# Placing split attention probabilities directly, and moving the Q and K residues to GpSimd, in a gated cross-attention and expert kernel

## The chip, the cores and the metric

One core of a Trainium2 chip runs the whole program in one launch. The metric is the device time in microseconds from start to end of one execution. TensorE (PE) does the matrix products, VectorE (DVE), ScalarE (ACT) and GpSimd (POOL) the elementwise work, SyncE (SP) issues most transfers. Each engine runs its own instructions strictly in program order and waits on semaphores that others raise.

## The reference

Layer norm, cross-attention over heads at each token, a gated residual, layer norm, a mixture of experts (top 6 of 64, and a shared expert), a gated residual. The part that matters here:

```
Q = (layernorm(x) @ Wq.T + bq).reshape(bs, sl, H, HD)     # H = 16 heads of HD = 64
K = (ctx @ Wk.T + bk).reshape(bs, sl, H, HD)
V = (ctx @ Wv.T + bv).reshape(bs, sl, H, HD)
score = einsum('bshd,bsgd->bshg', Q, K)        # 16 x 16 for each token
weight = softmax(score, axis=-1)
attn = einsum('bshg,bsgd->bshd', weight, V)
x = x + tanh(g_xattn[0]) * (attn @ Wo.T + bo)
x = x + tanh(g_ffn[0]) * experts(layernorm(x))
```

There are 4096 tokens (4 x 1024) of width 1024.

## The kernel before

Every float32 operand of a product is split into two float16 parts, hi (the value rounded) and lo (the residue, value minus hi), and a product is three matmuls: hi by hi, hi by lo, lo by hi.

**Value phase.** 16 blocks of 256 tokens. V comes from a Strassen-like scheme of seven products A11, S2, A12, S3, S1, A22, S4 a block, 12 matmuls of 512 columns each. For block i+1, during iteration i, ACT makes the hi part of each of the seven operands (`split_x`, L345), DVE the lo part (L411), POOL forms the sums S1 to S4 (`add_up`, L279 to L289). DVE drains the products (L424), ACT and POOL split the results (L372, L294), SP stores them (`store`, L239). The context block is loaded by SP (`load_ctx`, L223) into one of two buffers, `c_even` and `c_in`, in turn. In iteration i SP issues the load of block i+1 first, then two weight loads (L232, iterations 1 to 8), then the store of block i-1's last output, then three stores of block i, all in one queue.

**Attention phase.** Again 16 blocks. A block is 16 units: unit n is one 128-wide output chunk of Q (n below 8) or K (8 to 15), 24 matmuls of 256 columns into one of 4 PSUM banks (`project`, L1109 to L1111). After unit n, ACT and DVE each evict half of the bank to float32 (`keep`, L890 and L998), ACT makes the hi part (L901) and DVE the lo part (`split_qk`, L1004). While block b is projected, block b-1 is attended to, in four groups i = 0 to 3, started at the units in the table `PAIR`. For a group that starts at unit s: PE computes 24 score matmuls after unit s (`scores`, L1127); DVE takes scores with the mask and the maxima (L1017, L1023); POOL subtracts the maximum (`lower`, L801); ACT exponentiates (L905); DVE sums and inverts (L1028, L1032), POOL multiplies (`divide`, L809), all at unit s+1; DVE transposes 32 x 32 squares (L1038) and ACT makes the hi part (L911) at unit s+2; DVE makes the lo part (L1043) at unit s+3. The result `sc_w` holds each token group's square once. PE wants it in a 128 x 128 matrix whose other squares are zero: POOL's `place_probs` (L820) multiplies the broadcast of `sc_w` by a 0/1 pattern, over 2048 elements a partition, into `probs_t`. At unit s+4 PE does the 24 matmuls of `weigh` (L1144) with `probs_t`; ACT copies the result out (`keep_attn`, L921).

The order in which each engine does these is set by hand: `due(n, lag)` gives the groups whose unit plus lag is n, with the lags `SUMMED, TURNED, SPLIT, WEIGHED`; `X_AT` gives the units of the next block's layer norm (`stats`, `norm`, `hi`, `lo`, then `turn`, a transposing DMA of `xw` to `xt`, L704); `JOB_AT` those of some weight splits in blocks 12 to 14. The 10 blocks between run in a loop of two blocks a turn. After block 15 the last block's attention is interleaved with the first steps of the routing phase.

```
PAIR = [1, 5, 8, 11]
SUMMED, TURNED, SPLIT, WEIGHED = 1, 2, 3, 4
```

Of the kernel before, what the change touches and what calls it, by code (L numbers as in the profile page):

```python
# [10 lines left out]
F16 = mybir.dt.float16  # L11
# [7 lines left out]
P = 128  # L19
# [53 lines left out]
NP = 4  # L73
GROUPS = 2 * QUAD
SQ = 32
PAIR = [1, 5, 8, 11]
SUMMED, TURNED, SPLIT, WEIGHED = 1, 2, 3, 4
PEELED_END = 4
WO_SPLIT = 8
X_AT = {"stats": (3, 4), "norm": (5, 6), "hi": (7, 9), "lo": (8, 10), "turn": (9, 11)}  # L80
EARLY_JOBS = 5
JOBS_OF = {NBLK - 4: (0, 1), NBLK - 3: (2, 3), NBLK - 2: (4,)}
JOB_AT = (4, 10)

# [43 lines left out]
def value_phase(nc, sem, at, shared, ctx_t, w_qkv, b_v, v_dram):  # L128
# [91 lines left out]
    def sync_program(sp, ahead):  # L220
# [301 lines left out]
def attention_phase(nc, ctx, persistent, gains, wq_wo, x, ctx_t, w_qkv, b_qkv, b_v, w_o, v_dram, attn_dram):  # L522
# [22 lines left out]
    sc_t = at(217760, "sc_t", [P, 2, GROUPS, SQ], F32)  # L545
    sc_w = at(219808, "sc_w", [P, 2, 2, GROUPS, SQ], F16)
    attn = at(221856, "attn", [P, 2, 2, KC, SQ], F32)
# [17 lines left out]
    mask = small("mask", [P, SQ])  # L565
    own_square = at(226560, "own_square", [P, P // SQ, SQ], F16)

# [44 lines left out]
    probs_lo_made = sem("probs_lo_made")  # L612
    probs_placed = sem("probs_placed")
    attn_made = sem("attn_made")
# [23 lines left out]
    def make_mask(dve):  # L638
        dve.wait_ge(consts_made, 4)
        dve.tensor_reduce(mask[:], by_square.rearrange("p k c -> p c k"), AX_X, ALU.max).then_inc(mask_made, 1)  # L640
        dve.tensor_scalar(own_square[:], by_square, 0.0, None, ALU.is_equal).then_inc(mask_made, 1)

# [43 lines left out]
    def sync_program(sp, early, job):  # L686
# [62 lines left out]
        def step(b, attend, more):  # L749
# [10 lines left out]
            for n in range(UNITS):  # L760
# [3 lines left out]
                if attend:  # L764
                    for i in due(n, WEIGHED):
                        store(b.plus(-1), i)
# [14 lines left out]
    def gpsimd_program(pool, early):  # L781
# [43 lines left out]

# [7 lines left out]
        def step(b, attend, more):  # L833
            if not is_static(b, 0):
                split_ctx(b)
            for n in range(UNITS):
                if more:
                    for t in tile_at("stats", n):
                        deviation(b.plus(1), t)
                if attend:  # L840
                    for i in due(n, SPLIT):
                        if is_static(b, 1) and i == 0:
                            pool.wait_ge(projected, UNITS)
                            pool.wait_ge(valued["xo_lo_made"], SEVEN * NBLK)
                        place_probs(b.plus(-1), i)
                    for i in due(n, SUMMED):
                        divide(b.plus(-1), i)
                    for i in due(n, 0):
                        lower(b.plus(-1), i)
                if not more:  # L850
                    early(n)

        value[1](pool, ahead)
        steps(pool, step)
        return lower, divide, place_probs

    def scalar_program(act, early, job):
# [77 lines left out]
        def step(b, attend, more):  # L935
# [4 lines left out]
            for n in range(UNITS):  # L940
                keep(b, n)
                if n >= 1:
                    split_qk(b, n - 1)
                if attend:
                    for i in due(n, WEIGHED):
                        keep_attn(b.plus(-1), i)
                    for i in due(n, TURNED):
                        if is_static(b, 1) and i == 0:
                            for s in range(2):
                                act.wait_ge(valued["v_stored"][s], 16 * NBLK * OUTS // 2)  # L950
                        split_probs(b.plus(-1), i)
# [17 lines left out]
    def vector_program(dve, early, job):  # L969
# [31 lines left out]

        def split_qk(b, n):
            dve.wait_ge(qk_hi_made, b.times(QKC, n + 1))
            dve.tensor_tensor(part_of_qk(1, b, n), whole_chunk(n), part_of_qk(0, b, n), ALU.subtract  # L1004
                              ).then_inc(qk_lo_made, 1)

        def split_wo(m):
# [46 lines left out]
        def step(b, attend, more):  # L1054
            if is_static(b, 0):
                dve.wait_ge(bias_landed, 16)
                dve.wait_ge(mask_made, 2)
            for n in range(UNITS):
                keep(b, n)
                if n >= 2:  # L1060
                    split_qk(b, n - 2)
                if attend:
# [14 lines left out]
                if more:  # L1077
# [4 lines left out]
                    for t in tile_at("lo", n):  # L1082
                        split_x(b.plus(1), t)
            for n in range(QKC - 2, QKC):
                split_qk(b, n)

# [4 lines left out]
    def tensor_program(pe):  # L1091
# [42 lines left out]
        def weigh(a, i):  # L1134
            pe.wait_ge(probs_placed, a.times(NP, i + 1))
            if i == 0:
# [39 lines left out]
def routing_phase(nc, ctx, persistent, attention, wo, x, b_o, w_gate, w_shared_up, w_shared_down, attn_dram, rows_dram,  # L1176
# [270 lines left out]
    def gpsimd_program(pool):  # L1447
# [42 lines left out]

        lower, divide, place_probs = attend[1](pool, early)

# [24 lines left out]
        def step_0(t):  # L1517
            deviation(t)
            lower(LAST, 1)
            place_probs(LAST, 0)  # L1520
            divide(LAST, 1)
            set_constants()

        def step_1(t):
            lower(LAST, 2)
            place_probs(LAST, 1)
# [4 lines left out]
            place_probs(LAST, 2)  # L1531
            divide(LAST, 3)

        def step(t, up, down):
# [990 lines left out]
```

## Time and profile before

| what | value |
|---|---|
| median of 3 runs | 3414.22 us (3408.91 to 3418.16) |
| the profiled execution, its own time | 3414.35 us |
| its span, first to last instruction | 3412.0 us |
| mean granted TensorE clock, share of full | 0.938 |
| PE busy, share of the span | 3018.7 us, 88% |
| DVE busy | 2294.8 us, 67% |
| POOL busy | 1862.4 us, 55% |
| ACT busy | 1434.1 us, 42% |

Busy times are sums over the whole span; what an engine's work is worth in a stage is read from that stage. An engine's idle time is put down to the instruction of another engine whose semaphore came last. The value phase fills about the first 398 us, the attention phase the next 1150 us, routing and experts the rest.

### The profile page before, as it was taken

What the parts mean: (1) busy time and instruction counts of PE and PEld (TensorE: products, weight loads), DVE (VectorE), ACT (ScalarE), POOL (GpSimd) and SP (SyncE); (2) the same over time, 40 slices, a digit from 0 to 9 for tenths busy, and PEclk for the clock granted to TensorE, in tenths of its full rate; (3) what the DMA queues carried; (4) which work ended last, traced back from release to release, by engine and by line L of the source; (5) the groups of instructions that cost most, each with busy time, mean ns of one, the idle gap of its engine ahead of it and who ended that gap; (6) DMA issues with size and microseconds to landing.
All of it is one profiled execution on the core that took longest, in us unless ns stands there. A gap on an engine that the chain in (4) does not pass through costs nothing.

```text
span 3412.0 us, 78821 instructions
## 1 busy us (share of the span) xinstructions
PE 3018.7 (88%) x29440; PEld 1840.7 (54%) x29440; DVE 2294.8 (67%) x3608; ACT 1434.1 (42%) x2356; POOL 1862.4 (55%) x1471
## 2 busy tenths in 40 slices
PE   6888888787777777776999999899999999999997
PEld 2333566566666666663666665644444444444443
DVE  7665666566655666666788787676776776776774
ACT  3332344444444444452111111155555555555553
POOL 6555433434333334334555555657777777777774
PEclk8999998888888888887999999999999999999999
DMA  3433324223223222333544445479999999999996
GB/s 121 145 133 101 102 70 100 66 66 72 72 63 97 68 78 73 83 109 90 146 136 140 133 135 149 144 202 252 261 252 254 260 249 262 266 254 284 268 266 153
DMA packets 391294, 526.71 MB, mean 154 GB/s; under 512 B 238846, under 2 KB 286974, under 8 KB 382928
## 3 DMA queue, kind: packets, MB, share of 16 engines
q1 hardware_dynamic: 311248, 322.75, 30.9%
q0 software_dynamic: 79872, 201.48, 25.0%
q8 instruction: 129, 2.11, 0.3%
q14 instruction: 45, 0.37, 0.0%
HBM read 356.00 MB, written 201.79 MB: 163 GB/s over the span
## 4 chain that ended last, share of the span: by engine, by line
PE 66%; POOL 8%; DVE 6%; issue 4%; DMA 3%; ACT 1%; SPq 0%; POOLq 0%; DVEq 0%; ACTq 0%
POOL probs_t L820 6%; PE proj_ps L1109 5%; PE proj_ps L1110 4%; PE proj_ps L1111 4%; PE eturn_ps L2384 4%; PE v_ps L2395 4%; PE g_ps L2395 4%; PE edown_ps L2412 3%; PE v_ps L2397 3%; PE edown_ps L2414 3%; PE edown_ps L2413 3%; PE v_ps L2396 3%; PE g_ps L2397 3%; PE g_ps L2396 3%; PE o_ps L1866 3%
## 5 line engine op out<-in xcount | busy, mean ns | idle before, releaser
L2166 POOL DMA_INDIRECT out<-outs,target x252 | 399.3, 1585 | 218.9 <-ACT outs L2263 161.3
L2133 POOL DMA_INDIRECT rows<-rows_dram,index x256 | 391.6, 1530 | 118.7 <-POOL index L2129 60.1
L2285 DVE TENSOR_TENSOR ext_lo<-eturn_ps,ext_hi 128x1024 f16<-128x1024 f32 x254 | 310.7, 1223 | 200.4 <-ACT ext_hi L2220 200.4
L820 POOL TENSOR_TENSOR probs_t<-sc_w,own_square 128x2048 f16<-128x2048 f16 x64 | 261.2, 4082 | 227.4 <-DVE sc_w L1043 227.4
L2220 ACT ACTIVATE ext_hi<-eturn_ps 128x1024 f16<-128x1024 f32 x254 | 260.1, 1024 | 145.6 <-PE eturn_ps L2384 145.4
L890 ACT ACTIVATE whole<-proj_ps,bias 64x128 f32<-64x128 f32 x512 | 184.8, 361 | 309.0 <-PE proj_ps L1111 305.2
L1144 PE MATMUL attn_ps<-probs_t,values 128*64 128x128 f16 x1536 | 82.2, 283 | 260.3 <-POOL probs_t L820 250.2
L998 DVE TENSOR_SCALAR whole<-proj_ps,bias 64x128 f32<-64x128 f32 x512 | 182.3, 356 | 191.6 <-PE proj_ps L1111 184.5
L1109 PE MATMUL proj_ps<-xt,wq_wo_hi 128*128 128x256 f16 x1024 | 294.7, 288 | 15.2 <-issue 11.9
L1109 PE MATMUL proj_ps<-ct,wk_hi 128*128 128x256 f16 x1024 | 299.5, 292 | 0.0
L1110 PE MATMUL proj_ps<-ct,wk_hi 128*128 128x256 f16 x1024 | 298.5, 291 | 0.0
L1111 PE MATMUL proj_ps<-ct,wk_lo 128*128 128x256 f16 x1024 | 297.2, 290 | 0.0
L1110 PE MATMUL proj_ps<-xt,wq_wo_hi 128*128 128x256 f16 x1024 | 293.8, 287 | 0.0
L1111 PE MATMUL proj_ps<-xt,wq_wo_lo 128*128 128x256 f16 x1024 | 292.2, 285 | 0.0
L1473 POOL DMA_INDIRECT table_dram<-record,entry x192 | 231.8, 1207 | 75.6 <-issue 49.3
L2263 ACT ACTIVATE outs<-edown_ps,weight 128x512 f32<-128x512 f32 x252 | 173.2, 688 | 226.0 <-PE edown_ps L2414 215.7
L2357 DVE TENSOR_SCALAR outs<-edown_ps,weight 128x512 f32<-128x512 f32 x252 | 189.2, 751 | 104.2 <-PE edown_ps L2414 104.2
L508 PE MATMUL v_ps<-vw_hi,xo_hi 128*128 128x512 f16 x448 | 180.1, 402 | 73.8 <-DVE xo_lo L411 44.6
L2280 DVE SCALAR_TENSOR_TENSOR ew_lo<-ew_in,ew_hi 128x2048 f16<-128x2048 f32 (+1 forms) x128 | 223.8, 1748 | 0.4 <-ACT ew_hi L2207 0.4
L1144 PEld LDWEIGHTS attn_ps<-probs_t,values 128*64 128x64 f16 x1536 | 68.0, 150 | 278.3 <-POOL probs_t L820 267.7
L1866 PE MATMUL o_ps<-wq_wo_hi,at_hi 128*128 128x512 f16 x512 | 197.0, 385 | 6.5 <-DVE wq_wo_lo L1009 4.0
L921 ACT ACTIVATE attn<-attn_ps 64x256 f32<-64x256 f32 x256 | 96.9, 378 | 247.9 <-PE attn_ps L1144 245.7
(230 smaller groups left out, 8476.7 us busy)
## 6 DMA issues: line engine op xcount, KB each, us to landing
ew_in<-w_up SPq DMA_DIRECT2D x64, 1024.0 KB
ew_in<-w_down SPq DMA_DIRECT2D x64, 512.0 KB
c_in<-ctx_t SPq DMA_DIRECT2D x23, 1024.0 KB, 7.5
v_dram<-vt SPq DMA_DIRECT2D x64, 256.0 KB, 2.0
x_in<-x SPq DMA_DIRECT2D x16, 1024.0 KB, 5.5
values<-v_dram SPq DMA_DIRECT2D x32, 512.0 KB, 7.9
attn_dram<-attn SPq DMA_DIRECT2D x64, 256.0 KB, 2.1
a_in<-attn_dram SPq DMA_DIRECT2D x32, 512.0 KB, 4.2
```

The costliest lines, as they stand in the source:

```text
L820: pool.tensor_tensor(probs_t[:, i % 2].rearrange("p y g (k c) -> p (y g) k c", c=SQ), sc_w[:, i % 2].rearrange("p y g c -> p (y g) c").uns ...
L1109: pe.matmul(out, wh, mine[:, 0, k, :], start=(k == 0), stop=False)
L1110: pe.matmul(out, wh, mine[:, 1, k, :], start=False, stop=False)
L1111: last = pe.matmul(out, wl, mine[:, 0, k, :], start=False, stop=(k == KC - 1))
L1473: pool.indirect_dma_start(out=table_dram, out_offset=bass.IndirectOffsetOnAxis(ap=entry[:, par, k:k + 1], axis=0), in_=record[:, par, k, : ...
L1866: pe.matmul(to, stationary(0, c), moving(0, c), start=(c == 0), stop=False)
L2133: pool.indirect_dma_start(out=rows[par][:, k, :], out_offset=None, in_=rows_dram, in_offset=bass.IndirectOffsetOnAxis(ap=index[:, par, k:k ...
L2166: pool.indirect_dma_start(out=out, out_offset=bass.IndirectOffsetOnAxis(ap=target[:, k:k + 1], axis=0), in_=outs_of(e)[:, k, :], in_offset ...
L2220: act.activation(by_half(xt_hi, e, k), turned_ps(e, k).rearrange("p h k t -> p k h t"), ACT.Copy).then_inc(xt_hi_made, 1)
L2280: dve.scalar_tensor_tensor(w_lo[w], w_in[w], SCALE, w_hi[w], ALU.mult, ALU.subtract).then_inc(w_lo_made[part], 1)
L2285: dve.tensor_tensor(by_half(xt_lo, e, k), turned_ps(e, k).rearrange("p h k t -> p k h t"), by_half(xt_hi, e, k), ALU.subtract).then_inc(xt ...
L2395: pe.matmul(out, wh, xt_hi[par][:, c, :], start=(c == 0), stop=False)
```

## The change

- `place_probs` on POOL, its pattern `own_square` and the buffer `sc_w` are gone. `probs_t` is zeroed once, and ACT and DVE write the hi and lo parts into the four squares on its diagonal, four instructions of 32 partitions each where there was one of 128. `weigh` waits for DVE's lo parts.
- The lo parts of Q and K (`split_qk`) go from DVE to POOL, one unit behind instead of two.
- Groups start at units 1, 4, 7, 10; `weigh` comes at unit s+5; `keep_attn` has its own table `KEPT_AT`. ACT does `split_probs` and `exps` ahead of `split_qk`.
- `X_AT` and `JOB_AT` are shifted.
- Of the two functions `split_probs` in the diff the first is ACT's, the second DVE's.
- In the value phase, SP issues the load of block i+2 in iteration i, where it issued that of block i+1.

```diff
-PAIR = [1, 5, 8, 11]
-SUMMED, TURNED, SPLIT, WEIGHED = 1, 2, 3, 4
+PAIR = [1, 4, 7, 10]
+SUMMED, TURNED, SPLIT, WEIGHED = 1, 2, 3, 5
+KEPT_AT = [7, 10, 13, 15]
-X_AT = {"stats": (3, 4), "norm": (5, 6), "hi": (7, 9), "lo": (8, 10), "turn": (9, 11)}
+X_AT = {"stats": (2, 3), "norm": (5, 6), "hi": (7, 10), "lo": (8, 11), "turn": (9, 12)}
-JOB_AT = (4, 10)
+JOB_AT = (3, 9)
...
         for i in range(NBLK):
-            if i >= 1 and i + 1 < NBLK:
-                sp.wait_ge(sums_made, 4 * i)
-                sp.wait_ge(xo_lo_made, SEVEN * (i - 1) + A22 + 1)
-                load_ctx(i + 1, slice(0, KC), c_par_landed[(i + 1) % 2])
+            if i + 2 < NBLK:
+                sp.wait_ge(sums_made, 4 * (i + 1))
+                sp.wait_ge(xo_lo_made, SEVEN * i + A22 + 1)
+                load_ctx(i + 2, slice(0, KC), c_par_landed[i % 2])
...
-        def place_probs(a, i):
-
-            pool.wait_ge(probs_lo_made, a.times(NP, i + 1))
+        def split_qk(b, n):
+            pool.wait_ge(qk_hi_made, b.times(QKC, n + 1))
             pool.sem_inc(apart, 1)
-
-            pool.wait_ge(attn_made, a.times(2 * NP, 2 * (i - 1)))
-            pool.sem_inc(apart, 1)
-            pool.tensor_tensor(
-                probs_t[:, i % 2].rearrange("p y g (k c) -> p (y g) k c", c=SQ),
-                sc_w[:, i % 2].rearrange("p y g c -> p (y g) c").unsqueeze(2).broadcast_to([P, 2 * GROUPS, P // SQ, SQ]),
-                own_square[:].unsqueeze(1).broadcast_to([P, 2 * GROUPS, P // SQ, SQ]), ALU.mult
-            ).then_inc(probs_placed, 1)
+            pool.tensor_tensor(part_of_qk(1, b, n), whole_chunk(n), part_of_qk(0, b, n), ALU.subtract
+                               ).then_inc(qk_lo_made, 1)
...
+                pool.memset(probs_t[:], 0.0).then_inc(probs_zeroed, 1)
...
             for n in range(UNITS):
+                if n >= 1:
+                    split_qk(b, n - 1)
...
         def split_probs(a, i):
             act.wait_ge(probs_turned, a.times(NP, i + 1))
-            act.wait_ge(probs_placed, a.times(NP, i - 1))
-            act.activation(sc_w[:, i % 2, 0], sc_t[:, i % 2], ACT.Copy).then_inc(probs_hi_made, 1)
+            act.wait_ge(attn_made, a.times(2 * NP, 2 * (i - 1)))
+            for k in range(P // SQ):
+                last = act.activation(square(probs_t, k)[:, i % 2, 0, :, k * SQ:(k + 1) * SQ],
+                                      square(sc_t, k)[:, i % 2], ACT.Copy)
+            last.then_inc(probs_hi_made, 1)
...
         def split_probs(a, i):
             dve.wait_ge(probs_hi_made, a.times(NP, i + 1))
-            dve.tensor_tensor(sc_w[:, i % 2, 1], sc_t[:, i % 2], sc_w[:, i % 2, 0], ALU.subtract
-                              ).then_inc(probs_lo_made, 1)
+            for k in range(P // SQ):
+                here = square(probs_t, k)[:, i % 2, :, :, k * SQ:(k + 1) * SQ]
+                last = dve.tensor_tensor(here[:, 1], square(sc_t, k)[:, i % 2], here[:, 0], ALU.subtract)
+            last.then_inc(probs_lo_made, 1)
...
-                if n >= 2:
-                    split_qk(b, n - 2)
...
         def weigh(a, i):
-            pe.wait_ge(probs_placed, a.times(NP, i + 1))
+            pe.wait_ge(probs_lo_made, a.times(NP, i + 1))
```

The four `place_probs` calls beside the routing phase's first steps go too.

On SP at the start of the value phase, before (each row is one kind of transfer, with how many follow one another; the first row of each piece is block 1's load):

```order
L223 DMA c_in<-ctx_t 128x8x256
L239 DMA v_dram<-vt 128x1024 x3
L223 DMA c_even<-ctx_t 128x8x256
L232 DMA x_in<-w_qkv 128x1024 x2
L239 DMA v_dram<-vt 128x1024 x4
L223 DMA c_in<-ctx_t 128x8x256
```

and now:

```order
L224 DMA c_in<-ctx_t 128x8x256
L224 DMA c_even<-ctx_t 128x8x256
L240 DMA v_dram<-vt 128x1024 x3
L224 DMA c_in<-ctx_t 128x8x256
L233 DMA x_in<-w_qkv 128x1024 x2
```

Each context load has moved ahead of one iteration's stores, so that two are issued before the first store; in the steady part four stores now stand between a load and the iteration that uses it.

On DVE in the loop, the unit in which the lo part of group 0's probabilities is made, before (`whole` is a chunk of Q or K in float32, `sc` the scores):

```order
L998 TENSOR_SCALAR whole<-proj_ps,bias 64x128 x2
L1004 TENSOR_TENSOR qk_lo<-whole,qk_hi 128x128x2
L1043 TENSOR_TENSOR sc_w<-sc_t,sc_w 128x256
L973 BN_STATS stats<-x_in 128x6 x2
L975 REGISTER_ALU
```

and now:

```order
L994 TENSOR_SCALAR whole<-proj_ps,bias 64x128 x2
L1036 TENSOR_TENSOR probs_t<-sc_t,probs_t 32x8x32 x4
L1004 REGISTER_ALU
L1006 REGISTER_ALU
L1008 TENSOR_TENSOR sc<-score_ps,mask 32x256 x4
```

The residue of Q and K has left the unit, the one lo instruction has become four, and the next group's scores are taken in the same unit, behind them.

On POOL in the loop, around group 1, before (the register row ahead of L820 is its wait):

```order
L801 TENSOR_TENSOR sc<-sc,neg_max 128x256
L809 TENSOR_TENSOR sc<-sc,rsums 128x256
L818 REGISTER_ALU
L820 TENSOR_TENSOR probs_t<-sc_w,own_square 128x2048
L799 REGISTER_ALU
```

and now:

```order
L799 TENSOR_TENSOR sc<-sc,neg_max 128x256
L812 REGISTER_ALU
L814 TENSOR_TENSOR qk_lo<-whole,qk_hi 128x128x2
L807 TENSOR_TENSOR sc<-sc,rsums 128x256
L812 REGISTER_ALU
```

The long placement is gone, and a short subtraction stands between each of POOL's two steps of a group, waiting for ACT's hi part of that unit.

## Rows read from the trace of the kernel before

**Rows 1.** Stages: stretch, length, busy time by engine, granted clock, DMA.

```profile
460.00:1240.00 780.00, 602.31 (x6146) 499.37 (x6146) 471.24 (x1001) 339.04 (x800) 306.55 (x180) 0.87 0.29 71
1640.00:2085.00 445.00, 445.00 (x4377) 281.37 (x4376) 356.09 (x692) 66.06 (x115) 250.96 (x229) 1.00 0.49 137
```

**Rows 2.** What PE waited for, 677 to 824 us: total, times, longest.

```profile
PE attn_ps L1144 <- POOL probs_t L820: 30.9, 8, 6.5
PE proj_ps L1109 <- issue: 2.9, 1, 2.9
```

**Rows 3.** Chain that ended last, in order of time: start, length, what.

```profile
459.01 4.07 POOL probs_t L820
...
753.20 1.49 PE attn_ps L1144 x13
754.69 1.40 PE score_ps L1127 x24
...
847.27 5.53 DMA xt<-xw
...
1416.84 4.07 POOL probs_t L820
...
1608.23 4.06 POOL probs_t L820
```

**Rows 4.** ACT in order of time, block 0: start, length, line, what, idle before.

```profile
411.48 0.74 ACT L890 ACTIVATE whole<-proj_ps,bias 64x128 f32<-64x128 f32 x2 [1.38 <-PE proj_ps L1111]
...
414.10 0.74 ACT L890 ACTIVATE whole<-proj_ps,bias 64x128 f32<-64x128 f32 x2 [1.38 <-PE proj_ps L1111]
```

**Rows 5.** Groups of instructions, 677 to 824 us: busy us, mean ns, idle before.

```profile
L998 DVE TENSOR_SCALAR whole<-proj_ps,bias 64x128 f32<-64x128 f32 x64 | 22.8, 356 | 25.5 <-PE proj_ps L1111 24.6
L1004 DVE TENSOR_TENSOR qk_lo<-whole,qk_hi 128x256 f16<-128x256 f32 x32 | 20.8, 654 | 6.7 <-ACT qk_hi L901 5.8
...
L1017 DVE TENSOR_TENSOR sc<-score_ps,mask 32x256 f32<-32x256 f32 x32 | 13.4, 420 | 14.7 <-PE score_ps L1127 14.1
...
L809 POOL TENSOR_TENSOR sc<-sc,rsums 128x256 f32<-128x256 f32 x8 | 5.6, 706 | 21.8 <-DVE rsums L1032 21.8
...
L1043 DVE TENSOR_TENSOR sc_w<-sc_t,sc_w 128x256 f16<-128x256 f32 x8 | 3.3, 418 | 0.0
L911 ACT ACTIVATE sc_w<-sc_t 128x256 f16<-128x256 f32 x8 | 3.3, 412 | 2.9 <-DVE sc_t L1038 2.9
```

**Rows 6.** POOL in order of time, one placement of probabilities.

```profile
767.05 4.05 POOL L820 TENSOR_TENSOR probs_t<-sc_w,own_square 128x2048 f16<-128x2048 f16 x1 [3.71 <-DVE sc_w L1043]
```

**Rows 7.** DVE in order of time, the same stretch and after it.

```profile
768.83 3.34 DVE L989 TENSOR_TENSOR xw<-x_in,xw 128x1024 f16<-128x1024 f32 x1
...
777.90 1.18 DVE L989 TENSOR_TENSOR xw<-x_in,xw 128x1024 f16<-128x1024 f32 x1
```

**Rows 8.** PE in order of time, right after a turn of the loop.

```profile
803.34 0.42 PE L1111 MATMUL proj_ps<-xt,wq_wo_lo 128*128 128x256 f16 x1
803.56 0.42 PE L1109 MATMUL proj_ps<-xt,wq_wo_hi 128*128 128x256 f16 x1
```

**Rows 9.** SP in order of time, value phase: three of 13 context loads.

```profile
63.87 0.39 SPq L223 DMA_DIRECT2D c_even<-ctx_t  x1
...
223.51 0.39 SPq L223 DMA_DIRECT2D c_in<-ctx_t  x1
...
338.96 0.39 SPq L223 DMA_DIRECT2D c_even<-ctx_t  x1
```

**Rows 10.** ACT in order of time, value phase, after the second of these loads.

```profile
229.76 0.63 ACT L345 ACTIVATE xo_hi<-c_in 128x512 f16<-128x512 f32 x1 [8.44 <-DMA c_in<-ctx_t]
```

**Rows 11.** DVE in order of time, value phase, last use of `c_even`'s block.

```profile
220.57 1.04 DVE L411 TENSOR_TENSOR xo_lo<-c_even,xo_hi 128x512 f16<-128x512 f32 x1
```

**Rows 12.** PE in order of time, value phase, the same iteration.

```profile
237.76 0.39 PE L508 MATMUL v_ps<-vw_hi,xo_hi 128*128 128x512 f16 x1 [3.37 <-DVE xo_lo L411]
...
238.42 0.38 PE L508 MATMUL v_ps<-vw_hi,xo_hi 128*128 128x512 f16 x1
```

More of the change, by code:

```diff
@@ L545, in attention_phase @@
     sc_t = at(217760, "sc_t", [P, 2, GROUPS, SQ], F32)
-    sc_w = at(219808, "sc_w", [P, 2, 2, GROUPS, SQ], F16)
     attn = at(221856, "attn", [P, 2, 2, KC, SQ], F32)
@@ L565, in attention_phase @@
     mask = small("mask", [P, SQ])
-    own_square = at(226560, "own_square", [P, P // SQ, SQ], F16)
     with ExitStack() as banks:
@@ L612, in attention_phase @@
     probs_lo_made = sem("probs_lo_made")
-    probs_placed = sem("probs_placed")
+    probs_zeroed = sem("probs_zeroed")
     attn_made = sem("attn_made")
@@ L640, in make_mask @@
         dve.tensor_reduce(mask[:], by_square.rearrange("p k c -> p c k"), AX_X, ALU.max).then_inc(mask_made, 1)
-        dve.tensor_scalar(own_square[:], by_square, 0.0, None, ALU.is_equal).then_inc(mask_made, 1)
     shared = {"apart": apart, "c_in": c_in, "w_hi": w_hi, "w_lo": w_lo, "bias": bias, "mask": mask, "x_in": x_in,
@@ L764, in step @@
                 if attend:
-                    for i in due(n, WEIGHED):
+                    for i in [KEPT_AT.index(n)] if n in KEPT_AT else []:
                         store(b.plus(-1), i)
@@ L833, in step @@
         def step(b, attend, more):
-            if not is_static(b, 0):
+            if is_static(b, 0):
+                pool.wait_ge(projected, 1)
+                pool.wait_ge(valued["xo_lo_made"], SEVEN * NBLK)
+                pool.memset(probs_t[:], 0.0).then_inc(probs_zeroed, 1)
+            else:
                 split_ctx(b)
             for n in range(UNITS):
+                if n >= 1:
+                    split_qk(b, n - 1)
                 if more:
@@ L840, in step @@
                 if attend:
[L841 to L845, printed above, removed]
                     for i in due(n, SUMMED):
@@ L851, in step @@
                     early(n)
+            split_qk(b, UNITS - 1)
         value[1](pool, ahead)
         steps(pool, step)
-        return lower, divide, place_probs
+        return lower, divide
     def scalar_program(act, early, job):
@@ L941, in step @@
                 keep(b, n)
-                if n >= 1:
-                    split_qk(b, n - 1)
                 if attend:
-                    for i in due(n, WEIGHED):
-                        keep_attn(b.plus(-1), i)
                     for i in due(n, TURNED):
                         if is_static(b, 1) and i == 0:
-                            for s in range(2):
-                                act.wait_ge(valued["v_stored"][s], 16 * NBLK * OUTS // 2)
+                            act.wait_ge(probs_zeroed, 1)
                         split_probs(b.plus(-1), i)
@@ L953, in step @@
                         exps(b.plus(-1), i)
+                if n >= 1:
+                    split_qk(b, n - 1)
+                if attend and n in KEPT_AT:
+                    keep_attn(b.plus(-1), KEPT_AT.index(n))
                 if not more and 0 <= n - WO_SPLIT < KC:
@@ L1000, in keep @@
             last.then_inc(odd_kept, 1)
[L1002 to L1005, printed above, removed]
         def split_wo(m):
@@ L1056, in step @@
                 dve.wait_ge(bias_landed, 16)
-                dve.wait_ge(mask_made, 2)
+                dve.wait_ge(mask_made, 1)
             for n in range(UNITS):
                 keep(b, n)
-                if n >= 2:
-                    split_qk(b, n - 2)
                 if attend:
@@ L1083, in step @@
                         split_x(b.plus(1), t)
-            for n in range(QKC - 2, QKC):
-                split_qk(b, n)
         value[3](dve, ahead)
@@ L1489, in early @@
                 add_bias(Step(0))
-        lower, divide, place_probs = attend[1](pool, early)
+        lower, divide = attend[1](pool, early)
         def set_constants():
@@ L1519, in step_0 @@
             lower(LAST, 1)
-            place_probs(LAST, 0)
             divide(LAST, 1)
@@ L1525, in step_1 @@
             lower(LAST, 2)
-            place_probs(LAST, 1)
             divide(LAST, 2)
@@ L1530, in step_1 @@
             lower(LAST, 3)
-            place_probs(LAST, 2)
             divide(LAST, 3)
@@ L1539, in step @@
                 add_bias(t.plus(1))
-            if t.register is None and t.base == 2:
-                place_probs(LAST, 3)
             deviation(t)
```

## The prediction

> **What bounds the kernel now.** I read the stages first. From 460 to 1240 us, the steady attention phase, PE is busy 602 of 780 us at a granted clock of 0.87; from 1640 to 2085 us it is never idle and the clock is 1.00 [rows 1]. So the attention phase has time to give, and the later stage has none. Next the waits of PE in two blocks of the loop: almost all is `weigh` waiting for POOL's placement, 30.9 us in eight waits, and one gap of 2.9 us where the loop turns [rows 2]. The chain gives the period: block 1's first placement starts at 459.01, block 14's at 1416.84, 13 blocks, 73.7 us each [rows 3].
>
> What PE alone needs: ACT's evictions in block 0, where nothing but projection runs, start 2.62 us apart, one unit [rows 4]; a `weigh` takes 1.49 us and a `scores` 1.40 [rows 3]. A block is 16 x 2.62 + 4 x 2.89 = 53.5 us, and half a loop gap makes it 54.9. Of the other 18.8 us, 30.9 / 2 = 15.5 are the waits. The last 3.3 are PE's clock: after the loop gap matmuls start 0.22 us apart [rows 8], against 2.62 / 24 = 0.11, the lower of the two levels (1.2 and 2.4 GHz). With 4.5 interruptions a block, each costs about 0.73 us.
>
> Why `weigh` waits: DVE's lo part stands in unit s+3, behind two evictions (0.71) and a residue of Q or K (0.65), and takes 0.42 [rows 5]; POOL's placement takes 4.05 [rows 6]. That is 5.8 us after unit s+3 ends, while PE is there one unit, 2.6, later: 3.2 us late, where the rows show 3.9 on average.
>
> In the value phase context loads are issued from 63.87 to 338.96, 12 intervals of 22.9 us [rows 9]. Three matmuls take 0.66 us [rows 12], so the 84 of a block take 18.5. A load issued at 223.51 [rows 9] ends ACT's idle time of 8.44 us at 229.76 [rows 10], 6.25 later, and PE waits 3.37 for the operands that follow [rows 12].
>
> **Probabilities and groups.** POOL's 4.05 us leave the path. In their place DVE has four lo pieces where it had one. No row has this exact form; each is one 32-partition, 256-element instruction, as L1017 is, at 0.42, the same as the old whole (L1043). ACT's hi pieces go by its old instruction (L911), 0.41 each [rows 5]. Below that is at most nothing gained (fewer partitions did not make L1017 shorter); above, 0.73 if each met a POOL instruction. The lo part is then ready 0.71 + 4 x 0.42 = 2.4 us after unit s+3, and `weigh` stands at s+5, 5.2 us after it: 2.8 us in hand if DVE keeps pace.
>
> **Does DVE keep pace?** DVE is busy 471.2 of 780 us, 44.5 a block [rows 1]. The change takes 16 x 0.65 = 10.5 and 4 x 0.42 = 1.7 off and puts 16 x 0.42 = 6.7 on: 39.0. It must do all of that but four units' evictions (2.8), 36.2 us, between the first group's scores and the last `weigh`. On PE that stretch is 14 units, four `scores` and three `weigh`, 46.8 us, less 1.6 until the first scores can be read: 45.2. DVE also waits inside each group: for `lower` on POOL (at least L809's 0.71) and the exponential on ACT (0.41), for a Q/K subtraction and `divide` on POOL (2 x 0.71), and for ACT's hi pieces (1.65); that is 4.2 a group, of which the three units' evictions (2.1) cover half, 8.3 a block [rows 5]. So 36.2 + 8.3 = 44.5 against 45.2: level, without collisions.
>
> **Q and K residues on POOL.** 16 instructions of 256 elements a block. The nearest row is L809, 256 elements with two inputs, 0.71 us [rows 5]: 11.4 us on POOL, which gets rid of 16.2. The other bound is the placement's rate, 4.05 for 2048 elements, which is no slower an element; a cost above both is a rival below. On time they are covered: the result is next needed four units later by an eviction (10 us).
>
> Their real price is a collision. DVE's L989 took 3.34 us from 768.83 to 772.17, while POOL's placement ran from 767.05 to 771.10, and 1.18 us when POOL was quiet [rows 6, 7]; both its inputs lie in SBUF, as those of the new lo pieces do. The Trainium skill, page "SBUF — State Buffer", section "Who interferes with whom", says that a DVE instruction with two SBUF inputs and a GpSimd instruction that reads SBUF exclude each other for the length of the instruction; the trace agrees, 3.34 against 1.18. By that rule alone, with every POOL subtraction meeting such an instruction, it would be rival A in full.
>
> ACT's order sets the time of a subtraction, after the unit's eviction, and DVE's lo pieces come after its own eviction of the same unit: I take one collision a group, 4 x 0.71 = 2.8. DVE ends 2.8 - 0.7 = 2.1 us late at the last `weigh`; bounds are 0 and 16 x 0.71 = 11.4 us of collisions.
>
> The Trainium skill, page "GPSIMD Engine Reference", section "Performance pitfalls for Q7 kernels", gives about 2.9 cycles an element in place of 1.9 where the inner step is over 8 bytes, as in this read of two heads 512 bytes apart; as an estimate each subtraction would be 1.0 us, a block 1.2 us longer with four collisions, and the total 17 us above my forecast. No row here shows it, and my sum does not use it.
>
> **A block after.** 54.9 + 2.1 + 1.5 interruptions x 0.73 (1.1) = 58.1 us, against 73.7: 15.6 less, times 14 blocks, 218 us. Block 15 has the same waits but also the Wo splits on ACT and DVE, which stay: I take two thirds, 10 us (5 to 20). In the last block's attention a placement is still on the chain at 1608.23 [rows 3]; four of them go, 4.05 each, for 2.5 of added hi and lo pieces: 6 us (3 to 20).
>
> **Moved layer norm.** The second lo part moves from unit 10 to 11 and its transposing DMA to SP's unit 12. From the end of unit 11 PE has 4 units and two `weigh`, 13.5 us, until it needs it. DVE needs 0.71 + 1.12 + 0.84 (sums and inverse at L1017's length) + 1.18 to 3.34, then the DMA 5.53 [rows 3]: 9.4 to 11.5. It costs nothing with 2 to 4 us in hand, and what DVE is late comes off that.
>
> **Context loads.** SP now issues the load of block i+2 where that of i+1 stood. It waits for DVE's last split from that buffer, at 220.57 plus 1.04 = 221.61 [rows 11], and SP came to a load at 223.51, so no store is held up, and the data has 23 us instead of 6.25. An iteration can fall to 18.5, by 4.4; at least PE's wait of 3.37 should go. ACT keeps 4 of its 8.4 us idle, so it is not next. I take 3.9 x 13 = 51 us (44 to 57). Zeroing `probs_t` lies in block 0, where POOL has nothing else to do.
>
> **Sum.** 218 + 10 + 6 + 51 = 285 off the span of 3412.0: 3127, and with 2.35 us outside the span 3129 us. The profiled execution (3414.35) is at the median (3414.22), so this stands for the median.
>
> **Rivals.**
> A, *DVE becomes the bound through collisions.* All 16 subtractions collide: 11.4 us, 10.7 late, with a `weigh` wait in each group again: 54.9 + 10.7 + 3.3 = 68.9 a block, 14 x 4.8 = 67 off: 3280 us. Half of them: 5.7, 5.0 late, 62 a block: 3184. For it: 3.34 against 1.18. Against: the lo pieces fill 6.7 of DVE's 39.0 us, so a subtraction meets one only where the order brings them together.
> B, *the value phase keeps its period*, because S2 waits for three POOL sums after the last output's split: 3180 us. For it: PE's wait in rows 12 comes 8 us after the load has landed. Against: ACT's start of that string moves with the load.
> C, *slower: POOL's subtraction at a two-element inner loop is far dearer than L809.* POOL has else 306.6 / 780 x 73.7 = 29.0 less 16.2, 12.8 a block. With the value phase's gain given back (3.6 a block), it decides from (77.3 - 12.8) / 16 = 4.0 us an instruction, six times the row; at 4.5 us a block is 84.8 and the time about 3520.
> D, *the layer norm is late* by 3 us more than I allow: `xt` holds up each block, 3.7 with the clock, 52 us: 3181.
>
> **Chances.** Forecast 0.62, A beyond half 0.10, B 0.09, C 0.04, D 0.10, better than the forecast's floor 0.03, and 0.02 for an A so far beyond its price that nothing is left. The forecast's floor is 55.6 a block, 253 + 20 + 20 + 57 off: 3064; its ceiling (62 a block, 5, 3, 44) 3198. The range 3060 to 3215 takes in B, D and half of A. About 0.3% is what a measurement of this kernel can tell from no change: faster by more 0.94, within 0.02, slower 0.04.
>
> **What would show it.** `weigh`'s wait in two blocks falls from 30.9 to about 4 us, in the last group alone; period 58; granted clock from 460 us on above 0.95; POOL's new line near 0.7 us; DVE's new lo pieces at 0.42 with some near 1.1; ACT no longer waits for context loads, whose interval falls to about 19 us. Wrong if a wait shows in every group, if the subtraction is over 1.5 us, or if the load interval stays at 22.

## The result

The changed kernel takes 3143.57 us (median of 4 runs, 3141.32 to 3145.94), the kernel before 3412.39 (4 runs); the ratio is 0.921, 95% interval 0.9195 to 0.9227. The forecast was 3129 us, in a range of 3060 to 3215. The span fell from 3412.0 to 3139.9 us, by 272 where the forecast had 285. That the sum came out so close is in part luck: misses of both signs cancel in it.

**Where the time came from.** ACT's split of the context (`ct<-c_in`) opens a block of the attention phase, so its first and last start mark the stages. In order of time, before:

```profile
441.81 1.89 ACT L866 ACTIVATE ct<-c_in 128x2048 f16<-128x2048 f32 x1
...
1468.64 1.90 ACT L866 ACTIVATE ct<-c_in 128x2048 f16<-128x2048 f32 x1
```

and after, with one more block start between:

```profile
374.53 1.90 ACT L860 ACTIVATE ct<-c_in 128x2048 f16<-128x2048 f32 x1
...
611.08 1.89 ACT L860 ACTIVATE ct<-c_in 128x2048 f16<-128x2048 f32 x1
...
1221.76 1.89 ACT L860 ACTIVATE ct<-c_in 128x2048 f16<-128x2048 f32 x1
```

| stage | before us | after us | gain | forecast |
|---|---|---|---|---|
| up to block 1 (value phase, block 0) | 441.8 | 374.5 | 67.3 | 51 |
| blocks 1 to 14 | 1026.8 | 847.2 | 179.6 | 218 |
| block 15, its attention, the rest | 1943.4 | 1918.1 | 25.2 | 16 |

**Value phase.** SP's context loads, in order of time, after (six intervals apart):

```profile
100.91 0.39 SPq L224 DMA_DIRECT2D c_in<-ctx_t  x1
...
208.71 0.39 SPq L224 DMA_DIRECT2D c_in<-ctx_t  x1
```

The interval is 107.8 / 6 = 18.0 us, where it was 22.9 [rows 9]. PE is busy in all of that stretch, so it now sets the pace (the columns are those of [rows 1]):

```profile
100.91:208.71 107.80, 107.80 (x501) 48.89 (x500) 85.65 (x109) 48.43 (x78) 77.53 (x54) 1.00 0.53 176
```

**Attention phase.** A stage to hold against [rows 1] (its columns): PE busy 86% for 77%, granted clock 0.95 for 0.87.

```profile
460.00:1100.00 640.00, 547.63 (x6092) 461.98 (x6090) 460.06 (x954) 382.31 (x932) 313.52 (x306) 0.95 0.35 90
```

What PE waited for after, first in a block without a turn of the loop (611.08 to 668.22), then in the next, at whose start the loop turns (668.22 to 730.89):

```profile
PE attn_ps L1133 <- DVE probs_t L1036: 6.2, 4, 2.3
```
```profile
PE attn_ps L1133 <- DVE probs_t L1036: 5.6, 3, 2.5
PE proj_ps L1098 <- issue: 3.7, 1, 3.7
```

Against [rows 2] the waits fell from 30.9 to 11.8 us in two blocks, but they stand in nearly every group, not in the last alone. The blocks take 57.1 and 62.7 us.

Over all of blocks 1 to 14 (374.53 to 1221.76), and then in the last three of them (from 1030.51), in which ACT and DVE split weights besides:

```profile
PE attn_ps L1133 <- DVE probs_t L1036: 100.2, 48, 5.8
PE proj_ps L1098 <- issue: 16.9, 4, 5.4
```
```profile
PE attn_ps L1133 <- DVE probs_t L1036: 32.5, 11, 5.8
```

So `weigh` waits 7.2 us a block in the mean, and the last three blocks, with 10.8 us of waits each, take 62.7 to 65.0 us without a turn of the loop.

**What makes them.** DVE in order of time, after, over one group and a half:

```profile
636.93 3.12 DVE L1036 TENSOR_TENSOR probs_t<-sc_t,probs_t 32x256 f16<-32x256 f32 x4 [0.30 <-ACT probs_t L906]
640.07 1.72 DVE L1008 TENSOR_TENSOR sc<-score_ps,mask 32x256 f32<-32x256 f32 x4
641.83 0.42 DVE L1014 TENSOR_REDUCE neg_max<-sc 128x8 f32<-128x256 f32 x1
642.28 0.73 DVE L994 TENSOR_SCALAR whole<-proj_ps,bias 64x128 f32<-64x128 f32 x2
643.52 0.42 DVE L1019 TENSOR_REDUCE sums<-sc 128x8 f32<-128x256 f32 x1 [0.52 <-ACT sc L899]
643.98 0.20 DVE L1023 RECIPROCAL rsums<-sums 128x8 f32<-128x8 f32 x1
644.10 1.17 DVE L985 TENSOR_TENSOR xw<-x_in,xw 128x1024 f16<-128x1024 f32 x1
645.30 0.73 DVE L994 TENSOR_SCALAR whole<-proj_ps,bias 64x128 f32<-64x128 f32 x2
646.74 0.45 DVE L1029 STREAM_TRANSPOSE sc_t<-sc 128x256 f32<-128x256 f32 x1 [0.71 <-POOL sc L807]
647.21 0.73 DVE L994 TENSOR_SCALAR whole<-proj_ps,bias 64x128 f32<-64x128 f32 x2
648.94 3.12 DVE L1036 TENSOR_TENSOR probs_t<-sc_t,probs_t 32x256 f16<-32x256 f32 x4 [1.00 <-ACT probs_t L906]
```

and POOL in the same stretch:

```profile
637.57 2.17 POOL L814 TENSOR_TENSOR qk_lo<-whole,qk_hi 128x256 f16<-128x256 f32 x2 [3.17 <-ACT qk_hi L895]
642.43 0.62 POOL L799 TENSOR_TENSOR sc<-sc,neg_max 128x256 f32<-128x256 f32 x1 [2.68 <-DVE neg_max L1014]
644.12 2.01 POOL L814 TENSOR_TENSOR qk_lo<-whole,qk_hi 128x256 f16<-128x256 f32 x1 [1.08 <-ACT qk_hi L895]
646.10 0.61 POOL L807 TENSOR_TENSOR sc<-sc,rsums 128x256 f32<-128x256 f32 x1
```

It is a ring: lo pieces of one group, maxima of the next group behind them in the same unit, POOL's `lower`, ACT's exponential, DVE's sums, POOL's `divide` behind a subtraction, DVE's transpose, ACT's hi pieces, the next lo pieces. One turn is 648.94 - 636.93 = 12.0 us. On PE a group is three units, one `scores` and one `weigh`, and these two are shorter than the rows that the prediction took [rows 3]. PE after, in order of time, and `scores` in the chain after:

```profile
664.14 0.86 PE L1133 MATMUL attn_ps<-probs_t,values 128*64 128x128 f16 x24 [1.54 <-DVE probs_t L1036]
```
```profile
613.21 0.82 PE score_ps L1116 x24
```

The granted clock tells the two lengths of `weigh` apart (the column after the busy times): this one, and the one of [rows 3] in the kernel before, which came after a wait of 6.29 us:

```profile
664.14:665.00 0.86, 0.85 (x24) 0.70 (x24) 0.81 (x3) 0.82 (x3) 0.00 (x0) 1.00 0.00 0
```
```profile
753.20:754.69 1.49, 1.49 (x26) 1.32 (x28) 0.00 (x0) 0.00 (x0) 0.00 (x0) 0.50 0.04 11
```

So the 1.49 and 1.40 were read at the lower clock level. The trace before has `weigh` at 0.86 too, at 699.19 us. PE's turn is 3 x 2.62 + 1.68 = 9.5 us, so each group is late by what the ring exceeds it, until the units without a group catch up.

### The profile page after: what moved, and what is told of

It is laid out like the page before. It is cut to its first block, busy times and chain, and to the rows that moved or that the text cites. A ratio compares the mean times of both kernels' runs of the same rounds, so it can differ in the third digit from the quotient of the medians.

```text
span 3139.9 us, 79388 instructions
## 1 busy us (share of the span) xinstructions
PE 2927.1 (93%) x29440; PEld 1792.8 (57%) x29440; DVE 2268.0 (72%) x3543; ACT 1496.3 (48%) x2548; POOL 1881.4 (60%) x1664
## 4 chain that ended last, share of the span: by engine, by line
PE 68%; DVE 12%; issue 10%; ACT 4%; POOL 4%; DMA 1%; SPq 0%; POOLq 0%; ACTq 0%; DVEq 0%
PE eturn_ps L2368 5%; PE v_ps L2379 4%; PE g_ps L2379 4%; PE v_ps L2381 4%; PE v_ps L2380 4%; PE edown_ps L2396 4%; PE edown_ps L2397 4%; PE edown_ps L2398 4%; PE g_ps L2381 3%; PE g_ps L2380 3%; DVE probs_t L1036 3%; PE v_ps L509 3%; PE v_ps L511 3%; PE v_ps L510 3%; DVE sc L1008 3%
## 5 line engine op out<-in xcount | busy, mean ns | idle before, releaser
L814 POOL TENSOR_TENSOR qk_lo<-whole,qk_hi 128x256 f16<-128x256 f32 x256 | 285.9, 1117 | 333.3 <-ACT qk_hi L895 327.4
L1098 PE MATMUL proj_ps<-xt,wq_wo_hi 128*128 128x256 f16 x1024 | 286.6, 280 | 18.0 <-issue 16.9
L1098 PE MATMUL proj_ps<-ct,wk_hi 128*128 128x256 f16 x1024 | 288.7, 282 | 0.0
L1099 PE MATMUL proj_ps<-ct,wk_hi 128*128 128x256 f16 x1024 | 287.9, 281 | 0.0
L1099 PE MATMUL proj_ps<-xt,wq_wo_hi 128*128 128x256 f16 x1024 | 285.9, 279 | 1.9 <-issue 1.9
L1100 PE MATMUL proj_ps<-ct,wk_lo 128*128 128x256 f16 x1024 | 287.3, 281 | 0.0
L1100 PE MATMUL proj_ps<-xt,wq_wo_lo 128*128 128x256 f16 x1024 | 285.5, 279 | 0.0
L1036 DVE TENSOR_TENSOR probs_t<-sc_t,probs_t 32x256 f16<-32x256 f32 x256 | 177.8, 695 | 35.0 <-ACT probs_t L906 31.9
L509 PE MATMUL v_ps<-vw_hi,xo_hi 128*128 128x512 f16 x448 | 172.8, 386 | 29.1 <-DVE vw_lo L416 28.7
L2396 PE MATMUL edown_ps<-ew_hi,h_hi 128*128 128x512 f16 x512 | 194.1, 379 | 2.2 <-DVE h_lo L2282 2.2
L1852 PE MATMUL o_ps<-wq_wo_hi,at_lo 128*128 128x512 f16 x512 | 195.6, 382 | 0.0
```

What stands on the lines that cost most here:

```text
L509: pe.matmul(out, ch, wh, start=(k == 0), stop=False)
L814: pool.tensor_tensor(part_of_qk(1, b, n), whole_chunk(n), part_of_qk(0, b, n), ALU.subtract).then_inc(qk_lo_made, 1)
L1036: last = dve.tensor_tensor(here[:, 1], square(sc_t, k)[:, i % 2], here[:, 0], ALU.subtract)
L1098: pe.matmul(out, wh, mine[:, 0, k, :], start=(k == 0), stop=False)
L1099: pe.matmul(out, wh, mine[:, 1, k, :], start=False, stop=False)
L1100: last = pe.matmul(out, wl, mine[:, 0, k, :], start=False, stop=(k == KC - 1))
```

## The experiments

All were timed in three rounds against the kernel before on the same chip; ratios are to be compared, 0.001 is 3.4 us.

| run | what | median us | ratio (95%) |
|---|---|---|---|
| the change | | 3143.6 | 0.921 (0.9195 to 0.9227) |
| e1 | before, loads moved | 3349.1 | 0.980 (0.9786 to 0.9819) |
| e12 | e1 with direct placement | 3157.1 | 0.923 (0.9216 to 0.9247) |
| e2 | change, residues on DVE | 3105.7 | 0.909 (0.9077 to 0.9107) |
| e6 | change, old units | 3167.4 | 0.927 (0.9254 to 0.9288) |
| e3 | change, residues left out | 3059.0 | 0.896 (0.8941 to 0.8971) |
| e7 | change, straight read | 3097.7 | 0.907 (0.9058 to 0.9089) |
| e5 | change, maxima first | 3094.4 | 0.906 (0.9045 to 0.9083) |
| e4 | change, no loop | 3119.8 | 0.914 (0.912 to 0.915) |
| e9 | e2, no loop | 3075.7 | 0.901 (0.899 to 0.9032) |
| e10 | e9, maxima first | 3076.3 | 0.900 (0.8981 to 0.9011) |
| e11 | e10, copies earlier | 3087.4 | 0.903 (0.9012 to 0.9042) |
| e8 | e5, no loop | 3071.6 | 0.898 (0.8964 to 0.8994) |

### The parts of the change

**e1, the loads alone.** The load lines of the change's diff in the kernel before.

> The kernel before with nothing but the context loads moved one block ahead. If the late load is the whole of what the value phase lost, block 1 of the attention phase starts where the changed kernel has it, 67 us earlier than before, and the time is about 3412 - 67 = 3345 us; the load interval falls from 22.9 to 17.9 us. If, as the forecast had it, an iteration cannot go below 18.5 us, about 3361. If the DVE and POOL string of the value phase is the bound (rival B), 3412.

68 us (0.0198 of 3412). Block 1 opens at 375.72, where the whole change has it at 374.53, and the last block comes 1027.4 us later, as before (1026.8):

```profile
375.72 1.89 ACT L866 ACTIVATE ct<-c_in 128x2048 f16<-128x2048 f32 x1
...
1403.09 1.89 ACT L866 ACTIVATE ct<-c_in 128x2048 f16<-128x2048 f32 x1
```

So the order of the loads makes the whole gain of the value phase; rival B is out.

**e12, placement and loads.** The change with all its tables set back (`KEPT_AT`, `X_AT` and `JOB_AT` too) and the residues on DVE, two units behind as before:

```diff
-PAIR = [1, 4, 7, 10]
-SUMMED, TURNED, SPLIT, WEIGHED = 1, 2, 3, 5
+PAIR = [1, 5, 8, 11]
+SUMMED, TURNED, SPLIT, WEIGHED = 1, 2, 3, 4
...
-            pool.tensor_tensor(part_of_qk(1, b, n), whole_chunk(n), part_of_qk(0, b, n), ALU.subtract
+            dve.tensor_tensor(part_of_qk(1, b, n), whole_chunk(n), part_of_qk(0, b, n), ALU.subtract
```

> The kernel before with two parts of the change alone: the direct placement (with ACT's order that goes with it) and the context loads; residues on DVE, units as before, weigh at s+4. Placement theory: POOL's 4.05 us was the gain, the rest is small: 1.7 us of lo pieces 1.1 us behind unit s+3 are 2.8 us late against 2.6, so the waits are short and the time is about 3130 us, as good as the whole change. If the moved units carry the gain: about 3250 us.

3157 us: 0.057 below e1, 195 us, is the placement's with the new order on ACT. The whole change is 0.059 below e1, so that is nearly all that it gains besides the loads, though the units are the old ones.

**e2, residues back on DVE.** Only the last two lines of the diff above, two units behind as before.

> The changed kernel with the lo parts of Q and K back on DVE, two units behind, all else as changed. Ring theory: what bounds a block now is a ring of dependent steps through DVE, POOL and ACT, 12.0 us a group; the move takes three residues (1.3 us) into it, and takes out the hold-up of the lo pieces (3.1 to 1.7 us) and the subtraction that stands ahead of divide (1 to 2 us): about 11 us, so not slower, 3100 to 3143 us. Load theory (DVE's sum of work bounds): 7 us more of DVE work in a block, 3143 + 14 x 4 = about 3200 us.

Faster than the change by 0.012, 41 us. The load theory expected it slower, with 7 us more of DVE work in a block. DVE's busy time hardly moved (its third figure, 42.33 and 43.28): the residues came back, and the hold-ups of the lo pieces went. A block in the change and in e2:

```profile
611.08:668.22 57.14, 47.77 (x548) 40.33 (x545) 42.33 (x89) 35.46 (x88) 29.60 (x29) 0.96 0.35 93
```
```profile
599.70:654.70 55.00, 47.70 (x560) 40.85 (x558) 43.28 (x106) 35.52 (x88) 12.44 (x13) 0.97 0.41 97
```

With 1 us more on DVE the block is 2.1 us shorter, so the sum of DVE's work is not what sets it. DVE in order of time, and POOL in the same group:

```profile
637.20 1.70 DVE L1038 TENSOR_TENSOR probs_t<-sc_t,probs_t 32x256 f16<-32x256 f32 x4
```
```profile
641.28 0.61 POOL L799 TENSOR_TENSOR sc<-sc,neg_max 128x256 f32<-128x256 f32 x1 [7.79 <-DVE neg_max L1016]
643.22 1.38 POOL L807 TENSOR_TENSOR sc<-sc,rsums 128x256 f32<-128x256 f32 x1 [1.32 <-DVE rsums L1025]
```

The lo pieces are back at 4 x 0.42, nothing stands ahead of `divide`, and the ring turns in 11.1 us (637.20 to 648.30, the next such row). What `weigh` waits for in a block (599.7 to 654.7) has changed to ACT's copy of the group before:

```profile
PE attn_ps L1139 <- ACT attn L915: 4.1, 3, 2.3
```

From e12 to e2 the new units give 0.014, 47 us; from e2 to the change the move to POOL takes 41 back.

**e6, the old units.** The change with only its tables set back.

> The changed kernel with the tables of the kernel before: groups at units 1, 5, 8, 11, weigh at s+4, the old places of layer norm, attention copies and weight jobs. If the moved units matter: the lo part is ready 0.7 + 3.1 us after unit s+3 and PE is there after 2.6 us plus the scores, so each weigh waits 1 to 2 us more, 4 to 8 us a block, about 3200 us. If they do not (the ring alone bounds): 3143 us.

0.006, 20 us slower, between the two times expected: with the residues on POOL the units are worth less than half of what they are worth in e2. PE's wait in a block (619.1 to 677.9) is 8.2 us in four, 2 more than in the change.

```profile
PE attn_ps L1133 <- DVE probs_t L1036: 8.2, 4, 5.2
```

### The ring

**e3, no read on POOL.**

```diff
-            pool.tensor_tensor(part_of_qk(1, b, n), whole_chunk(n), part_of_qk(0, b, n), ALU.subtract
-                               ).then_inc(qk_lo_made, 1)
+            pool.memset(part_of_qk(1, b, n), 0.0).then_inc(qk_lo_made, 1)
```

> The changed kernel with POOL's subtraction replaced by a memset of the same place, so that POOL reads nothing there: the residues of Q and K are left out. Collision theory: DVE's lo pieces fall from 0.70 to 0.42 us each and the ring from 12.0 to about 10 us a group, below what PE needs (10.6 or less), so the waits of weigh nearly vanish: 3143 - 14 x 4.5 = about 3080 us. If the ring is made by the order of instructions alone and not by the hold-ups, the waits stay: 3120 to 3143 us.

0.0255, 87 us less. Groups of instructions, 600 to 900 us (busy, mean ns, idle before):

```profile
L1035 DVE TENSOR_TENSOR probs_t<-sc_t,probs_t 32x256 f16<-32x256 f32 x92 | 38.3, 417 | 13.9 <-ACT probs_t L905 12.8
...
L814 POOL MEMSET qk_lo<- 128x256 f16 x89 | 29.5, 331 | 145.2 <-ACT qk_hi L894 145.2
```

The lo pieces fall to 0.417 (0.728 in the change, in the same stretch), a block without a loop turn to 51.1 us (585.79 to 636.93), and its waits to 1.9 us:

```profile
PE attn_ps L1132 <- ACT attn L917: 1.9, 3, 1.3
```

So PE's own need is 49.2 us a block at most, not 53.5.

**e7, a straight read.**

```diff
-            pool.tensor_tensor(part_of_qk(1, b, n), whole_chunk(n), part_of_qk(0, b, n), ALU.subtract
-                               ).then_inc(qk_lo_made, 1)
+            pool.tensor_tensor(part_of_qk(1, b, n), whole[:, n % WHOLE].rearrange("p h t -> p (h t)").rearrange(
+                "p (t h) -> p t h", h=2), part_of_qk(0, b, n), ALU.subtract).then_inc(qk_lo_made, 1)
```

> The changed kernel with POOL's subtraction reading its float32 operand straight through (256 consecutive elements) where it read pairs 512 bytes apart: the residues come out at wrong places, the work is the same. If the step of the read sets its price (the page GPSIMD Engine Reference of the Trainium skill, section Performance pitfalls for Q7 kernels), the subtraction falls from 1.0 us undisturbed to about 0.62, the length of lower and divide, DVE's lo pieces are held up less (3.1 to 2.4 us a group), and the time to about 3110 us. If the price lies in the write or the float16 operand, 1.0 us and 3143 us stay.

0.0138, 47 us less. The subtraction's durations (min, median, max), 450 to 1000 us, in the change and in e7:

```profile
L814 POOL TENSOR_TENSOR qk_lo<-whole,qk_hi x147: 973/1044/2127, 450.1 to 999.7; 128x256 f16<-128x256 f32 x147
```
```profile
L814 POOL TENSOR_TENSOR qk_lo<-whole,qk_hi x156: 728/791/1834, 452.1 to 995.1; 128x256 f16<-128x256 f32 x156
```

Undisturbed (the shortest) the subtraction takes 0.97 us with the step and 0.73 without, so the step of the read costs a quarter of a microsecond an instruction, a third more. The page "GPSIMD Engine Reference" of the Trainium skill, section "Performance pitfalls for Q7 kernels", says half more an element. What is left above the 0.62 of `lower` the run does not explain. That 4 us of POOL a block move 47 us in all fits the ring, in which they lie; DVE's lo pieces, less held up, shorten it too (0.728 to 0.528 from 600 to 900 us), and the run does not part the two.

**e5, the link cut by order.** On DVE:

```diff
                 if attend:
+                    for i in due(n, 0):
+                        maxima(b.plus(-1), i)
                     for i in due(n, SPLIT):
                         split_probs(b.plus(-1), i)
...
-                    for i in due(n, 0):
-                        maxima(b.plus(-1), i)
```

> The changed kernel with one order changed on DVE: in a unit the next group's scores and maxima come ahead of this group's lo pieces. Ring theory: the 12.0 us ring holds because the next group's maxima wait behind 3.1 us of lo pieces; with that link cut the groups can follow PE (10.6 us), at the price of lo parts 2.2 us later, which a weigh at unit s+5 has about in hand: 3143 - 14 x 3 = about 3100 us. If not the order but the hold-ups by POOL alone make the waits, or if the later lo parts cost as much as they give: 3143 us or more.

0.0147, 50 us less, with every instruction the same: the lo pieces still take 0.694 on average from 450 to 1000 us and the subtraction 1.08 (0.724 and 1.13 in the change). The hold-ups remain, but the three steps from group to group in a block are now 11.0, 9.6 and 9.1 us, about PE's pace, where the change has up to 12.0:

```profile
613.49 2.78 DVE L1036 TENSOR_TENSOR probs_t<-sc_t,probs_t 32x256 f16<-32x256 f32 x4
624.47 2.02 DVE L1036 TENSOR_TENSOR probs_t<-sc_t,probs_t 32x256 f16<-32x256 f32 x4
634.11 2.76 DVE L1036 TENSOR_TENSOR probs_t<-sc_t,probs_t 32x256 f16<-32x256 f32 x4
643.22 3.16 DVE L1036 TENSOR_TENSOR probs_t<-sc_t,probs_t 32x256 f16<-32x256 f32 x4 [1.00 <-ACT probs_t L906]
```

PE's wait in a block (596.5 to 650.5) is halved:

```profile
PE attn_ps L1133 <- DVE probs_t L1036: 3.2, 2, 2.8
```

This settles it for the ring against the collisions alone: shortening the ring (e2, e3, e7) and cutting it (e5) each give time back. The hold-ups are not free for all that: e3, in the old order but without them, is 37 us below e5.

### The turn of the loop, and the best version

**e4, the loop written out.**

```diff
-        with eng.Fori(0, (NBLK - 2 - PEELED_END) // 2) as j:
-            for r in range(2):
-                step(Step(2 + r, j, 2), True, True)
-        for b in range(NBLK - PEELED_END, NBLK):
+        for b in range(2, NBLK):
             step(Step(b), True, b + 1 < NBLK)
```

> The changed kernel with the attention loop written out (12 blocks straight, no turn of a loop). In the changed kernel the blocks alternate between 57.3 and 63 us. If the loop turn on PE (gap of 3.7 to 5.4 us and the slow clock after it) makes the difference, every block takes about 57.5 us and the time is 3143 - 5 x 5.5 = about 3115 us. If the ring theory holds strictly (the group chain bounds and PE's gap only shifts the waits), the gain is smaller, 0 to 10 us. If it is the values or x load at that place, nothing changes.

0.0076, 26 us. The five passes of the loop have four jumps back, and PE's four waits of "issue" in the change stand there; in e4 there is none. By ACT's splits the four blocks after a jump are 5.4, 4.7, 7.5 and 5.1 us shorter in e4, 5.7 each, and the other ten differ by less than 1. The first of the four (63.4 us in the change, from 547.72 to 611.08) has its match in e4 in a block of 58.0, and the block after that takes 57.8:

```profile
605.24 1.90 ACT L857 ACTIVATE ct<-c_in 128x2048 f16<-128x2048 f32 x1
...
663.04 1.90 ACT L857 ACTIVATE ct<-c_in 128x2048 f16<-128x2048 f32 x1
```

**e9, e2 without the loop.** The edits of e2 and e4.

> The changed kernel with the Q and K residues on DVE and the attention loop written out: the two gains measured apart, 38 and 24 us, add up if the loop turn is paid beside the ring: 3143 - 62 = about 3080 us. If PE's gap at the turn was in part the time the ring needed anyway: 3090 to 3105 us.

0.901; 0.9092 - 0.0076 is 0.902, so the two gains add up.

**e10, and the maxima first.** The edits of e9 and e5.

> The changed kernel with the Q and K residues on DVE, the loop written out and DVE's maxima ahead of the lo pieces. In the run with the first two alone the longest waits of weigh were for ACT's copy of the attention before (51 us in 38 waits), no longer for the lo pieces (23 us in 6). If the ring is already broken there, cutting its link again gives little: 3060 to 3076 us. If the two add up as in the changed kernel: 3076 - 49 = about 3027 us, which is below what PE alone needs for a block (about 50 us), so not to be had in full.

0.900, the same as e9. With the residues on DVE the lo pieces are short and cutting the link gains nothing more; the wait only changes its name, in a block of e9 (591.1 to 646.0) and of e10 (593.2 to 647.2):

```profile
PE attn_ps L1136 <- ACT attn L912: 4.0, 3, 2.3
```
```profile
PE attn_ps L1136 <- DVE probs_t L1035: 4.2, 3, 1.6
PE attn_ps L1136 <- ACT attn L912: 0.5, 1, 0.5
```

**e11, ACT's copies a unit earlier.** e10 with:

```diff
-KEPT_AT = [7, 10, 13, 15]
+KEPT_AT = [6, 9, 12, 15]
```

> As the run before it, with ACT's copy of a group's attention in the unit of its weigh (6, 9, 12, 15) and not one later. If weigh waits because the copy stands behind an eviction and ACT's own waits, those waits (about 1.3 us each, 3 a block) go: 14 x 3 = 40 us less than that run. If ACT's lag behind PE is what makes the copy late, its place changes little: within 10 us of that run.

0.903, 11 us slower than e10, with intervals that just part. Where a copy stands is not what makes it late. Why it is slower is not shown.

**e8, maxima first and no loop, residues on POOL.** The edits of e5 and e4.

> The changed kernel with DVE's maxima ahead of the lo pieces and the loop written out, the Q and K residues left on POOL. It differs from e10 by the place of the residues alone. If the move to POOL costs only through the ring, cut here, it is as fast as e10, ratio 0.900 (3070 to 3080 us). If POOL's hold-ups cost by themselves, as in the changed kernel (38 us), it stays at 3095 us or more. By the sum of the two gains measured alone (49 and 26 us) it would be 3069 us.

0.898 (0.8964 to 0.8994), 3071.6 us, level with e10 and the fastest that computes everything: 79 us below the change by the ratios. So with the link cut it makes no difference that shows whether POOL or DVE takes the residues; in the change the move cost 41 us because it lengthened a ring that the order on DVE had closed. What makes the 3 to 5 us a block for which PE still waits in e5, e9 and e10 is not shown.

## Why the prediction was right, and where it was not

**The direction and the sum.** POOL's 4.05 us was what `weigh` waited for, and without it the attention phase shrinks: e12 shows it without the rest of the attention phase's changes, 195 us. The load's lateness was right in kind and too small in size: forecast 51, measured 67. The floor of 18.5 us came from three matmuls read as 0.66 us; over six intervals it is 18.0, and the iteration goes all the way down to it, where the forecast stopped half a microsecond above its own floor.

**"Does DVE keep pace?" is the step that failed.** I added DVE's work and waits over the whole block (44.5 against 45.2 us) and so put 2.1 us at the last `weigh`. The dependences between two groups close a ring that turns once a group; it was 12.0 us against PE's 9.5, and the wait came in nearly every group, 7.2 us a block in the mean. That is one of the signs by which the prediction said it would be wrong. A sum over the block cannot see such a ring.

**The collisions** were right in kind (3.12 us of lo pieces against 1.70 without a subtraction), but I took one a group of 0.71; there are two beside such a group of lo pieces, of 1.0 to 1.1 us. They cost it 1.4 us, twice the forecast. The estimate from the Trainium skill's page "GPSIMD Engine Reference", 1.0 us, which my sum did not use, was the better one, and the row of `divide` was not a near enough neighbour.

**PE's floor of 53.5 us** was too high by 4: `weigh` and `scores` were read from rows at the lower clock, right after a wait. By luck that miss hid most of the one on the waits: 58.1 us were forecast a block, 60.5 measured.

**The loop turn** was taken at 2.9 us and 0.7 for the clock; e4 measures 5.7. But half of it was charged to each of 14 blocks, as for seven turns, and there are four: 25 us against 23, again two misses that cancel.

**Block 15 and the last attention** were forecast at 10 and 6 us. By PE's rows the projection of block 15 ends 11.3 us sooner after ACT's split, and the last `weigh` another 6.6. The other 7 of the 25 us fall behind it; what made them is not shown.

Of the rivals, A is what happened in kind, with a wait in nearly every group: four hold-ups of 1.4 us a block are the 5.7 of its half, and the block took 60.5 us where that had 62. The total stayed 40 us below its 3184: by the table, 16 in the blocks, 16 by the loads and 9 behind them. B is refuted by e1. C did not come (1.04 us, not 4). D, a late layer norm, shows in no wait of PE.

## What to carry to other kernels

Where each engine runs in program order, follow one item of work through all engines and back to the place where the next item must pass, and compare that turn with the bound engine's time for an item; sums of busy time over a stage do not see it. Before moving work to an idle engine, ask whether its instruction lies in that ring, and first look whether a mere swap of two instructions opens it. Read the price of a PE instruction with the granted clock beside it.

## What the runs showed of the hardware

- GpSimd and VectorE hold each other up in both directions. POOL's subtraction at 644.12 took 2.01 us while DVE's L985 (644.10, 1.17 us) ran, and two subtractions stretch four lo pieces from 1.70 to 3.12 us. In e3, where POOL only writes in their place, the pieces stay at 0.417 each. Both agree with the section "Who interferes with whom" of the Trainium skill's page "SBUF — State Buffer": a VectorE instruction with two SBUF inputs contends with a GpSimd instruction that reads SBUF, not with one that only writes it.
- The 24 matmuls of `weigh` took 0.86 us where the granted clock was 1.00, and 1.49 where it was 0.50. Rows right after a wait can be either: 0.86 at 664.14 in the change, after 1.54 us, and 1.49 at 753.20 in the kernel before, after 6.29.
- A turn of the loop costs PE more than its gap: the gap before was 2.9 us [rows 2], the four in the change 3.7 to 5.4, 16.9 together, and taking the four turns away made the four blocks 22.7 us shorter. What lengthens the gap is not shown.
